# The last pair's short step is scored before the loop's last value products, and ScalarE's last table load moves behind a copy

## The chip, the cores and the metric

The kernel runs on one Trainium2 chip, on all 8 of its cores. Each core computes one of the 8 batch elements by itself; nothing passes between them. The metric is the device time in microseconds (us) of the slowest core, as the median of 3 runs.

## The reference

x is [8, 512, 128] in fp32, so a core has 512 rows of 128.

```python
x = x + 0.5 * ffn(layernorm(x), w_gate, w_up, w_down)      # 128 -> 384 -> 128, silu(gate) * up, int8-scaled weights
x = x + attention(layernorm(x))                            # its own layernorm (gamma, beta) inside
x = x + 0.5 * ffn(layernorm(x), w_gate, w_up, w_down)      # the same weights once more

# attention: 16 heads of 64, causal
q, k, v = split(xn @ w_qkv.T);  q = q * 64 ** -0.5
sim = where(causal, -max, q @ k.T);  attn = softmax(sim - max(sim))
out = (attn @ v) @ w_out.T + b_out
```

## The kernel before, in words

The kernel is written by hand for each engine: every engine has its own list of instructions in program order, and semaphores tie the lists together. An engine never passes an instruction that waits. So the order in which an engine's part of the code is written is the order in which it works.

The 512 rows are four tiles of 128. Two tiles are a chunk: chunk 0 is tiles 0 and 1, chunk 1 is tiles 2 and 3. The three stages are the first feed-forward network, the attention and the second feed-forward network. Both networks work by chunks; the second takes chunk 1 first (in the code `a = CHUNKS` is chunk 1 and `b` is chunk 0).

The attention works by pairs of heads, `n` from 0 to 7, and `LAST` is 7. A pair has three steps, `s = 3n, 3n+1, 3n+2`, one per set of query tiles (`STEP_TILES`). In pairs 0 to 6 the short tiles 0 and 1 come first, then tile 3, then tile 2. The last pair has another order: step 21 is tile 3 (512 keys), step 22 is tile 2 (384 keys), and step 23 is tiles 0 and 1 (128 and 256 keys). A step uses slot `s % 3` of the PSUM banks and of the buffers in SBUF.

One step passes through these hands; h is the head of the pair, 0 or 1:

- `scores(s)`, TensorE (the trace's PE), L745: query times key into the slot's two banks. It waits until the slot's former contents have been copied out.
- `maxima(s, h)`, VectorE (DVE), L523: adds the mask and takes the row maximum.
- `exponentials(s, h)`, ScalarE (ACT), L350: exp with the row sum.
- `recips(s, h)`, VectorE, L529, then `normalise(s)`, GpSimd (POOL), L280: one over the sum, times the probabilities.
- `transpose_probs(s)`, TensorE, L758: waits for both heads' probabilities.
- `copy_probs(s)`: half of the result is copied to SBUF by ScalarE (L357) and half by VectorE (L534).
- `step_values(s)`, TensorE, L798: value products. In the pairs of the loop the three steps' products are issued together by `pair_values(n)`.
- `copy_output` (L366) and `copy_last_output` (L370), ScalarE: the attention output of a pair goes to SBUF. `outputs` (L817) on TensorE multiplies it by its part of w_out.

Behind the loop stands an end that is laid out step by step. For each chunk c, PSUM `b_sum[c]` collects four things: the residual by a product with the identity (`residual(c)`, L643), the output product of pair 6 (`outputs(LAST - 1, c)`), and that of pair 7 (`outputs(LAST, c)`). The layernorm of the second network reads the sum from PSUM: statistics on VectorE (L434, L440, L445), the power on GpSimd (L243), the normalised tile on VectorE (L455). Then TensorE transposes it (`ffn_input`, L630) and the network starts (L648, L688). Chunk 1 is closed by steps 21 and 22, chunk 0 by step 23.

ScalarE holds one set of function tables. The loop uses Exp, the second network uses Silu; `load_table(ACT.Silu)` (L299) puts the load and a one-element use of it where it is written.

Of the kernel before, what the change touches and what calls it, by code (L numbers as in the profile page):

```python
# [36 lines left out]
def build_program(nc):  # L37
# [10 lines left out]
    with ctx:  # L48
# [248 lines left out]
        def _(act):  # L297
            def load_table(func):
                act.activation(table[:, :], minus_half[:, 0:1], func)  # L299
# [46 lines left out]
            def exponentials(s, h):  # L346
                act.wait_ge(maxima_ready, 2 * s + h + 1)
                for i in range(len(tiles_of(s))):
                    cols = block_cols(s, i)
                    last = act.activation(prob[h][:, s % SLOTS, cols], b_s[s % SLOTS][h][:, cols], ACT.Exp, bias=stat(negm, s, i, h),  # L350
                                          scale=-1.0, accum_out=stat(rsum, s, i, h))
                last.then_inc(exps_ready, 1)

            def copy_probs(s):
                blocks = 2 * cols_of(s) // P
                act.wait_ge(probsT_done, s + 1)
                act.activation(pt[:, s % SLOTS, 0:blocks, 0:DH],  # L357
                               b_s[s % SLOTS][0][:, 0:blocks * DH].rearrange("p (b q) -> p b q", q=DH), ACT.Copy).then_inc(pt_ready[0], 1)
# [5 lines left out]
            def copy_output(n):  # L364
                act.wait_ge(pv_done, n + 1)
                act.activation(o_sb[n % 2][:, :], b_o[:, :], ACT.Copy).then_inc(o_ready, 1)  # L366

            def copy_last_output(c):
                act.wait_ge(pv_done, (LAST + 2, LAST + 1)[c])
                act.activation(chunk(o_sb[LAST % 2], c), b_last[c], ACT.Copy).then_inc(o_ready, 1)  # L370
# [19 lines left out]
            for n in range(LAST):  # L390
                for s in range(3 * n, 3 * n + 3):
                    copy_probs(s)
                exponentials(3 * n + 3, 0)
                exponentials(3 * n + 3, 1)
                exponentials(3 * n + 4, 0)
                exponentials(3 * n + 4, 1)
                copy_output(n)
                if n == LAST - 1:
                    break
                exponentials(3 * n + 5, 0)  # L400
                exponentials(3 * n + 5, 1)
                if n + 2 < PAIRS:
                    copy_queries(n + 2)
                if n in (0, 2):
                    qk_weights_hi({0: 2, 2: 3}[n])
            copy_probs(3 * LAST)
            exponentials(3 * LAST + 2, 0)
            copy_probs(3 * LAST + 1)
            exponentials(3 * LAST + 2, 1)
            load_table(ACT.Silu)  # L410
            copy_last_output(1)
            copy_probs(3 * LAST + 2)
            copy_last_output(0)
            a, b = CHUNKS, CHUNKS + 1
            copy_sum(a)
# [9 lines left out]
        def _(dve):  # L425
# [92 lines left out]
            def maxima(s, h):  # L518
                if h == 0:
                    dve.wait_ge(scores_done, s + 1)  # L520
                for i, q in enumerate(tiles_of(s)):
                    tile = b_s[s % SLOTS][h][:, block_cols(s, i)]
                    last = dve.tensor_tensor_reduce(tile, tile, mask[:, SEQ - P * (q + 1):], scale=-1.0, scalar=-MASKED,  # L523
                                                    op0=ALU.add, op1=ALU.min, accum_out=stat(negm, s, i, h))
                last.then_inc(maxima_ready, 1)

            def recips(s, h):
                dve.wait_ge(exps_ready, 2 * s + h + 1)
                dve.reciprocal(stats_of(rrec, s, h), stats_of(rsum, s, h)).then_inc(recips_ready, 1)  # L529
# [62 lines left out]
            maxima(3 * LAST + 1, 1)  # L592
            recips(3 * LAST, 1)
            recips(3 * LAST + 1, 0)
            recips(3 * LAST + 1, 1)
            maxima(3 * LAST + 2, 0)
            maxima(3 * LAST + 2, 1)
            copy_probs(3 * LAST)
            copy_probs(3 * LAST + 1)
# [22 lines left out]
        def _(pe):  # L622
# [102 lines left out]
            def scores(s):  # L725
                n = s // 3
                if s == 0:
                    pe.wait_ge(early_q_ready, 1)
                    pe.wait_ge(early_k_ready, 1)
                elif s == 1:  # L730
                    pe.wait_ge(early_q_ready, 2)
                    pe.wait_ge(early_k_ready, 2)
                elif s == 3:
                    pe.wait_ge(early_q_ready, 3)
                    pe.wait_ge(early_k_ready, 3)
                elif s % 3 == 0:
                    pe.wait_ge(queries_copied, n - 1)
                    pe.wait_ge(keys_copied, n - 1)
                if s >= SLOTS:

                    for ready in pt_ready:
                        pe.wait_ge(ready, s - SLOTS + 1)
                for i, q in enumerate(tiles_of(s)):
                    for h in range(2):
                        last = pe.matmul(b_s[s % SLOTS][h][:, block_cols(s, i)], q_sb[n % 2][half(h), q * P:(q + 1) * P],  # L745
                                         k_sb[n % 2][half(h), 0:(q + 1) * P], start=True, stop=True)
                last.then_inc(scores_done, 1)
# [54 lines left out]
            def pair_values(n):  # L802
                if n == 0:
                    pe.wait_ge(early_v_ready, QT)
                elif n <= VROUNDS:
                    pe.wait_ge(values_copied, n)
                else:
                    pe.wait_ge(out_added, n)
                for i in range(3):
                    tiles = tiles_of(3 * n + i)  # L810
                    last = step_values(3 * n + i, b_o[:, tiles[0] * P:(tiles[-1] + 1) * P], i == 0, i == 2)
                last.then_inc(pv_done, 1)
# [40 lines left out]
            for n in range(LAST):  # L853
                for s in range(3 * n, 3 * n + 3):
                    transpose_probs(s)
                scores(3 * n + 3)
                scores(3 * n + 4)
                if n == LAST - 1:
                    break
                scores(3 * n + 5)  # L860
                pair_values(n)
                if n + 2 < PAIRS:
                    keys(n + 2)
                pair_outputs(n)
                if n + 2 < PAIRS:
                    queries(n + 2)
                if n < VROUNDS:
                    values(n)
            pair_values(LAST - 1)
            scores(3 * LAST + 2)  # L870


            transpose_probs(3 * LAST)
            pe.wait_ge(out_added, LAST - 1)
# [6 lines left out]
            transpose_probs(3 * LAST + 2)  # L881
            pe.wait_ge(o_ready, LAST + 1)
            outputs(LAST, 1, b_sum[1], stop=True).then_inc(out_done, 1)
            residual(0)
            step_values(3 * LAST + 2, b_last[0], True, True).then_inc(pv_done, 1)
            outputs(LAST - 1, 0, b_sum[0])
            pe.wait_ge(o_ready, LAST + 2)
            outputs(LAST, 0, b_sum[0], stop=True).then_inc(out_done, 1)
# [39 lines left out]
```

## Time and profile before

| | |
|---|---|
| median of 3 runs | 110.29 us (110.22 to 110.33) |
| the profiled execution: its own time | 110.36 us |
| the profiled execution: span of the slowest core | 108.5 us |
| spans of the 8 cores | 107.8 to 108.5 us |
| granted TensorE clock, every core | 1.00 |

The span runs from the first to the last instruction on the core; the time of an execution also holds what lies around it, here 1.9 us. All times on the axis below are us from the start of the span of the slowest core, core 6. The end of the attention that the change touches lies between about 86 and 98.5 us, and the second network fills the rest.

### The profile page before, as it was taken

To read this page: it belongs to the slowest core of one execution; us is meant where nothing else is said; L and a number is where in the kernel's file an instruction comes from. 1 tells how busy PE (TensorE), PEld (TensorE's weight loads), DVE (VectorE), ACT (ScalarE), POOL (GpSimd) and SP (SyncE) were. 2 spreads that over 40 slices of the span, in tenths; PEclk is the share of its full clock that TensorE was granted. 3 is DMA by queue.
4 is the path that set the end of the run, shared out by engine and by line. 5 is a ranking of instruction groups with operands and counts; after the bars stand their busy time and mean duration, and the time that the engine had idled before them with its cause. 6 is when DMAs were issued, how large, how long until landed. Compare 5 with 4: busy or idle time off the path is not lost.

```text
span 108.5 us, 2730 instructions; the slowest of 8 cores (107.8 to 108.5 us)
## 1 busy us (share of the span) xinstructions
PE 101.8 (94%) x996; PEld 73.0 (67%) x998; DVE 76.6 (71%) x284; ACT 70.5 (65%) x205; POOL 48.0 (44%) x91
## 2 busy tenths in 40 slices
PE   5999959999999999999999999999999999998990
PEld 2359845534867668785868776688687687766890
DVE  0486673995796599579759965976995788258651
ACT  5116825589789569666955975596696688932530
POOL 6326026729819714900873292068049044622000
PEclk9999999999999999999999999999999999999999
DMA  2889910000000000000000000000000000000002
GB/s 54 183 268 240 311 80 0 0 3 0 9 0 3 6 0 0 0 6 0 0 6 0 3 0 0 6 0 0 6 0 0 3 6 0 0 6 0 0 0 97
DMA packets 2317, 3.52 MB, mean 32 GB/s; under 512 B 384, under 2 KB 1408, under 8 KB 2304
## 3 DMA queue, kind: packets, MB, share of 16 engines
q1 hardware_dynamic: 2304, 3.34, 10.8%
q8 instruction: 8, 0.13, 0.5%
q14 instruction: 5, 0.04, 0.1%
HBM read 3.08 MB, written 0.26 MB: 31 GB/s over the span
## 4 chain that ended last, share of the span: by engine, by line
PE 76%; ACT 10%; DVE 8%; POOL 2%; issue 2%; ACTq 0%; POOLq 0%; DVEq 0%
PE bank L745 16%; PE bank L798 13%; PE bank L758 10%; PE bank L624 6%; PE bank L635 5%; ACT prob L350 5%; PE bank L817 5%; PE bank L648 5%; PE bank L688 4%; PE bank L626 3%; PE bank L625 3%; PE bank L723 3%; PE bank L630 2%; POOL rstd L243 1%; DVE xn L455 1%
## 5 line engine op out<-in xcount | busy, mean ns | idle before, releaser
L280 POOL TENSOR_SCALAR prob<-prob,rrec 128x128 f32<-128x128 f32 (+2 forms) x64 | 32.7, 532 | 34.1 <-DVE rrec L529 34.1
L350 ACT ACTIVATE prob<-bank,negm 128x128 f32<-128x128 f32 (+2 forms) x64 | 32.9, 531 | 8.9 <-DVE negm L523 8.9
L523 DVE CUSTOM_DVE_ANT_0 bank<-bank,mask 128x128 f32<-128x128 f32 (+2 forms) x64 | 29.6, 514 | 1.2 <-PE bank L745 1.0
L745 PE MATMUL bank<-k,q 64*128 64x128 f32 (+3 forms) x128 | 20.2, 446 | 0.3 <-DVE k L516 0.3
L798 PEld LDWEIGHTS bank<-pt,v 128*64 128x64 f32 x288 | 16.1, 137 | 5.4 <-issue 4.1
L798 PE MATMUL bank<-pt,v 128*64 128x128 f32 (+1 forms) x288 | 19.4, 288 | 0.0
L534 DVE COPY pt<-bank 128x384 f32<-128x384 f32 (+1 forms) x24 | 13.2, 596 | 3.0 <-PE bank L758 3.0
L745 PEld LDWEIGHTS bank<-k,q 64*128 64x128 f32 x128 | 10.9, 186 | 5.0 <-issue 4.3
L357 ACT ACTIVATE pt<-bank 128x384 f32<-128x384 f32 (+1 forms) x24 | 11.8, 528 | 3.4 <-PE bank L758 3.4
L758 PEld LDWEIGHTS bank<-ident,prob 64*128 64x128 f32 x320 | 11.0, 139 | 3.9 <-issue 2.7
L350 ACT ACTIVATION_READ_ACCUMULATOR prob<-bank,negm 128x1 f32 x64 | 13.4, 209 | 0.0
L758 PE MATMUL bank<-ident,prob 64*128 64x64 f32 x320 | 12.5, 226 | 0.0
L529 DVE RECIPROCAL rrec<-rsum 128x1 f32<-128x1 f32 (+1 forms) x48 | 7.7, 160 | 3.8 <-ACT prob L350 2.5
L243 POOL TENSOR_TENSOR rstd<-vareps,minus_half 128x2 f32<-128x2 f32 x6 | 4.2, 696 | 13.3 <-DVE vareps L445 13.3
L817 PE MATMUL bank<-wo,o 128*128 128x128 f32 x64 | 9.5, 288 | 0.3 <-ACT o L370 0.3
L817 PEld LDWEIGHTS bank<-wo,o 128*128 128x128 f32 x64 | 7.9, 191 | 2.2 <-ACT o L366 1.2
L523 DVE DVE_READ_ACCUMULATOR2_ANT negm<- 128x1 f32 x64 | 9.0, 141 | 0.0
L635 PE MATMUL bank<-zero_bf 128*128 128x512 bf16 x14 | 6.1, 599 | 1.4 <-POOL zero_bf L230 1.3
L362 ACT ACTIVATE q<-bank 128x512 f32<-128x512 f32 x6 | 3.6, 599 | 5.4 <-PE bank L626 5.4
L539 DVE COPY k<-bank 128x512 f32<-128x512 f32 x6 | 4.2, 692 | 4.2 <-PE bank L626 4.2
L688 PE MATMUL bank<-wdown,h_f 128*128 128x128 f32 x48 | 6.8, 284 | 0.3 <-DVE h_f L468 0.2
L624 PE MATMUL bank<-xa_lo,wqk_hi 128*128 128x512 f32 x14 | 7.0, 498 | 0.0
(72 smaller groups left out, 128.7 us busy)
## 6 DMA issues: line engine op xcount, KB each, us to landing
wqk<-w_qk SPq DMA_DIRECT2D x4, 256.0 KB, 6.5
wffn_i<-w_ffn SPq DMA_DIRECT2D x3, 192.0 KB, 4.8
wv<-w_v SPq DMA_DIRECT2D x2, 256.0 KB, 6.5
wo<-w_o SPq DMA_DIRECT2D x1, 512.0 KB, 8.3
xres<-x SPq DMA_DIRECT2D x2, 128.0 KB, 3.0
out<-xres SPq DMA_DIRECT2D x2, 128.0 KB, 1.7
bout<-b_out SPq DMA_DIRECT2D x1, 128.0 KB, 7.6
vec<-vectors SPq DMA_DIRECT2D x1, 1.0 KB, 4.7
```

What stands on the lines that cost most here:

```text
L280: last = pool.tensor_scalar(cols, cols, stat(rrec, s, i, h), 1.0, ALU.mult, ALU.mult)
L350: last = act.activation(prob[h][:, s % SLOTS, cols], b_s[s % SLOTS][h][:, cols], ACT.Exp, bias=stat(negm, s, i, h), scale=-1.0, accum_out= ...
L357: act.activation(pt[:, s % SLOTS, 0:blocks, 0:DH], b_s[s % SLOTS][0][:, 0:blocks * DH].rearrange("p (b q) -> p b q", q=DH), ACT.Copy).then ...
L523: last = dve.tensor_tensor_reduce(tile, tile, mask[:, SEQ - P * (q + 1):], scale=-1.0, scalar=-MASKED, op0=ALU.add, op1=ALU.min, accum_out ...
L534: dve.tensor_copy(pt[:, s % SLOTS, 0:blocks, DH:], b_s[s % SLOTS][1][:, 0:blocks * DH].rearrange("p (b q) -> p b q", q=DH)).then_inc(pt_re ...
L624: pe.matmul(dst, lhs[0], rhs[1], start=start, stop=False)
L635: pe.matmul(into[:, :], zero_bf[:, 0:P], zero_bf[:, :], start=True, stop=True)
L688: last = pe.matmul(b_down[f][c][:, t * P:(t + 1) * P], h_f[:, i, t * P:(t + 1) * P], wdown[:, j * P:(j + 1) * P], start=(j, t) == (0, 0), ...
L745: last = pe.matmul(b_s[s % SLOTS][h][:, block_cols(s, i)], q_sb[n % 2][half(h), q * P:(q + 1) * P], k_sb[n % 2][half(h), 0:(q + 1) * P], s ...
L758: last = pe.transpose(b_s[s % SLOTS][part][:, at:at + DH], prob[h][rows, s % SLOTS, b * P:(b + 1) * P], ident[rows, rows])
L798: last = pe.matmul(into[half(h), dst], v_sb[:, g, kt, head * DH:(head + 1) * DH], turned.rearrange("p b q -> p (b q)"), start=start and kt ...
L817: last = pe.matmul(into[:, t * P:(t + 1) * P], o_sb[n % 2][:, q * P:(q + 1) * P], wo[:, n, :], start=start and t == 0, stop=stop and t == ...
```

## The change

Three moves, and nothing is added or removed:

1. `scores(23)` on TensorE goes ahead of `pair_values(6)`. With it `exponentials(23, 0)` on ScalarE goes ahead of `copy_output(6)`, and `maxima(23, 0)` on VectorE goes ahead of `recips(22, 1)`.
2. `exponentials(23, 1)` keeps its place between `copy_probs(21)` and `copy_probs(22)` roughly: where head 0 of step 23 stood, head 1 now stands. The table load of Silu goes from before `copy_last_output(1)` to behind `copy_probs(23)`.
3. `step_values(23)` on TensorE goes ahead of `residual(0)`.

```diff
@@ ScalarE
                 exponentials(3 * n + 4, 1)
+                if n == LAST - 1:
+                    exponentials(3 * LAST + 2, 0)
                 copy_output(n)
...
             copy_probs(3 * LAST)
-            exponentials(3 * LAST + 2, 0)
+            exponentials(3 * LAST + 2, 1)
             copy_probs(3 * LAST + 1)
-            exponentials(3 * LAST + 2, 1)
-            load_table(ACT.Silu)
             copy_last_output(1)
             copy_probs(3 * LAST + 2)
+            load_table(ACT.Silu)
             copy_last_output(0)
@@ VectorE
             recips(3 * LAST + 1, 0)
+            maxima(3 * LAST + 2, 0)
             recips(3 * LAST + 1, 1)
-            maxima(3 * LAST + 2, 0)
             maxima(3 * LAST + 2, 1)
@@ TensorE
                 scores(3 * n + 4)
+                scores(3 * n + 5)
+                pair_values(n)
                 if n == LAST - 1:
                     break
-                scores(3 * n + 5)
-                pair_values(n)
...
-            pair_values(LAST - 1)
-            scores(3 * LAST + 2)
...
+            step_values(3 * LAST + 2, b_last[0], True, True).then_inc(pv_done, 1)
             residual(0)
-            step_values(3 * LAST + 2, b_last[0], True, True).then_inc(pv_done, 1)
```

ScalarE from the last two exponentials of step 22 on. In a row stand the line, the operation, what it writes from what it reads, and the size. `o` is written by the output copies, `pt` by the probability copies, and `table` is the one-element use behind the table load. Before:

```order
L350 ACTIVATE prob,rsum<-bank,negm 128x384 x2
L366 ACTIVATE o<-bank 128x512
L357 ACTIVATE pt<-bank 128x8x64
L350 ACTIVATE prob,rsum<-bank,negm 128x128
L350 ACTIVATE prob,rsum<-bank,negm 128x256
L357 ACTIVATE pt<-bank 128x6x64
L350 ACTIVATE prob,rsum<-bank,negm 128x128
L350 ACTIVATE prob,rsum<-bank,negm 128x256
L299 ACT_TABLE_LOAD
L299 ACTIVATE table<-minus_half 128x1
L370 ACTIVATE o<-bank 128x256
L357 ACTIVATE pt<-bank 128x6x64
```

And the same stretch of ScalarE in the changed kernel:

```order
L350 ACTIVATE prob,rsum<-bank,negm 128x384 x2
L350 ACTIVATE prob,rsum<-bank,negm 128x128
L350 ACTIVATE prob,rsum<-bank,negm 128x256
L366 ACTIVATE o<-bank 128x512
L357 ACTIVATE pt<-bank 128x8x64
L350 ACTIVATE prob,rsum<-bank,negm 128x128
L350 ACTIVATE prob,rsum<-bank,negm 128x256
L357 ACTIVATE pt<-bank 128x6x64
L370 ACTIVATE o<-bank 128x256
L357 ACTIVATE pt<-bank 128x6x64
L299 ACT_TABLE_LOAD
L299 ACTIVATE table<-minus_half 128x1
```

The output copy of pair 6 and the first probability copy now stand behind one more pair of exponentials, and the two copies in front of which the table load stood come ahead of it.

TensorE from the loop's last scores to the last output products (`bank<-k,q` are scores, `bank<-pt,v` value products, `bank<-ident,prob` transposes, `bank<-wo,o` output products, `bank<-xres,ident` the residual). Before:

```order
L745 MATMUL bank<-k,q 128x384 x2
L798 MATMUL bank<-pt,v 64x256 x2
L798 MATMUL bank<-pt,v 64x128 x16
L745 MATMUL bank<-k,q 128x128 x2
L745 MATMUL bank<-k,q 128x256 x2
L758 MATMUL bank<-ident,prob 128x64 x16
...
L817 MATMUL bank<-wo,o 128x128 x2
L643 MATMUL bank<-xres,ident 128x256
L798 MATMUL bank<-pt,v 64x256 x2
L798 MATMUL bank<-pt,v 64x128 x2
L817 MATMUL bank<-wo,o 128x128 x4
```

The same places of TensorE in the changed kernel, where every line number is one higher:

```order
L746 MATMUL bank<-k,q 128x384 x2
L746 MATMUL bank<-k,q 128x128 x2
L746 MATMUL bank<-k,q 128x256 x2
L799 MATMUL bank<-pt,v 64x256 x2
L799 MATMUL bank<-pt,v 64x128 x16
L759 MATMUL bank<-ident,prob 128x64 x16
...
L818 MATMUL bank<-wo,o 128x128 x2
L799 MATMUL bank<-pt,v 64x256 x2
L799 MATMUL bank<-pt,v 64x128 x2
L644 MATMUL bank<-xres,ident 128x256
L818 MATMUL bank<-wo,o 128x128 x4
```

The four scores of step 23 moved over the eighteen value products of pair 6, and the residual of chunk 0 moved behind the four value products of step 23. The trace counts two records for an fp32 product of this list and one for a transpose.

## Rows read from the trace of the kernel before

**Rows 1.** The page: busy time by engine, and the last chain by engine

```profile
PE 101.8 (94%) x996; PEld 73.0 (67%) x998; DVE 76.6 (71%) x284; ACT 70.5 (65%) x205; POOL 48.0 (44%) x91
PE 76%; ACT 10%; DVE 8%; POOL 2%; issue 2%; ACTq 0%; POOLq 0%; DVEq 0%
```

**Rows 2.** The chain that ended last, 90.6 to 95.1 us: start, duration, what

```profile
90.69 0.60 ACT pt L357
91.28 0.81 ACT prob L350 x4
92.09 0.38 ACT pt L357
92.47 0.81 ACT prob L350 x4
...
93.30 1.28 ACT L299
...
94.80 0.28 ACT o L370
```

**Rows 3.** Timeline of TensorE, 86 to 101 us: start, duration, engine, line, form, count, idle before

```profile
86.90 2.40 PE L798 MATMUL bank<-pt,v 128*64 128x256 f32 x36
89.23 0.93 PE L745 MATMUL bank<-k,q 64*128 64x128 f32 x8
89.99 0.66 PE L758 MATMUL bank<-ident,prob 64*128 64x64 f32 x16
...
91.21 0.59 PE L758 MATMUL bank<-ident,prob 64*128 64x64 f32 x12
91.72 0.71 PE L817 MATMUL bank<-wo,o 128*128 128x128 f32 x4
92.36 1.75 PE L798 MATMUL bank<-pt,v 128*64 128x128 f32 x28
94.04 0.81 PE L758 MATMUL bank<-ident,prob 64*128 64x64 f32 x12
95.12 0.71 PE L817 MATMUL bank<-wo,o 128*128 128x128 f32 x4 [0.27 <-ACT o L370]
95.67 0.60 PE L643 MATMUL bank<-xres,ident 128*128 128x256 f32 x2
96.20 0.87 PE L798 MATMUL bank<-pt,v 128*64 128x256 f32 x8
97.00 1.27 PE L817 MATMUL bank<-wo,o 128*128 128x128 f32 x8
98.46 0.44 PE L630 MATMUL bank<-ident,xn 128*128 128x128 f32 x2 [0.19 <-DVE xn L455]
...
100.90 0.43 PE L630 MATMUL bank<-ident,xn 128*128 128x128 f32 x2
```

**Rows 4.** Timeline of ScalarE, 89 to 98 us

```profile
89.61 0.61 ACT L366 ACTIVATE o<-bank 128x512 f32<-128x512 f32 x1
...
94.70 0.37 ACT L370 ACTIVATE o<-bank 128x256 f32<-128x256 f32 x1
94.97 0.48 ACT L357 ACTIVATE pt<-bank 128x384 f32<-128x384 f32 x1
```

**Rows 5.** Timeline of VectorE, 88 to 102 us

```profile
89.20 0.16 DVE L529 RECIPROCAL rrec<-rsum 128x1 f32<-128x1 f32 x1 [0.36 <-ACT prob L350]
...
90.20 0.30 DVE L523 CUSTOM_DVE_ANT_0 bank<-bank,mask 128x128 f32<-128x128 f32 x1 [0.27 <-PE bank L745]
...
90.80 0.14 DVE L523 DVE_READ_ACCUMULATOR2_ANT negm<- 128x1 f32 x1
...
92.50 0.15 DVE L529 RECIPROCAL rrec<-rsum 128x2 f32<-128x2 f32 x1
...
100.10 0.73 DVE L455 TENSOR_SCALAR xn<-bank,bnmv,rstd 128x128 f32<-128x128 f32 x2 [0.33 <-POOL rstd L243]
```

**Rows 6.** Timeline of GpSimd, 88 to 95 us

```profile
92.75 1.65 POOL L280 TENSOR_SCALAR prob<-prob,rrec 128x128 f32<-128x128 f32 x4 [1.87 <-DVE rrec L529]
```

## The prediction, written before the changed kernel ran

> **What bounds the kernel now.** I read the page first. TensorE is busy for 94% of the span and holds 76% of the chain that ended last [rows 1]. For most of the span only less TensorE work would help, and this change removes none. So the question is where TensorE waits for another engine in the stretch that the change touches.
>
> For that I read the chain that ended last between 90 and 96 us. From 90.69 us it leaves TensorE and runs through ScalarE: a probability copy (step 21), exponentials (step 23, head 0), a copy (22), exponentials (23, head 1), then the table load from 93.30 us for 1.28 us, its one-element use, and the output copy [rows 2]. Only then does TensorE come back, with the output product of pair 7 for chunk 1, at 95.12 us and after a wait marked with 0.27 us [rows 3].
>
> The timeline of TensorE shows what that output copy really depended on. The value products of steps 21 and 22 run from 92.36 for 1.75 us, so their result stood at 94.11. The copy began at 94.70 [rows 3, 4]. Nothing but the ScalarE queue, the table load in it, lies between. From 95.12 us on, the chain is fixed: output product, layernorm of chunk 1, its transposes at 98.46, the second network. Whatever brings the product at 95.12 forward brings the end forward, as far as the rest follows.
>
> **The change, step by step.** The handover from one engine to the next is taken as 0.05 us: the copy at 94.70 takes 0.37, and the product starts at 95.12 [rows 3, 4].
>
> Scores of step 23 ahead of the values of pair 6. TensorE's work is the same, in another order. The values take 2.33 us (86.90 to 89.23) and the scores 0.76 (89.23 to 89.99) [rows 3]. Their bank was copied out before the scores of step 22, so nothing new is waited for. Now the scores run from 86.9 to about 87.7, the values to about 90.0, and the transposes of step 21 start at 89.99 as before. What it costs to go from scores to values to transposes and not from values to scores to transposes no row shows by itself; the bounds are 0.2 either way (the starts of neighbours in rows 3 fall up to 0.1 ahead of the modelled end of the one before, twice). I take 0.
>
> VectorE. The maxima of (23, 0) waited for TensorE until 90.20; from there to the end of the last accumulator read is 0.74 us (90.80 + 0.14) [rows 5]. Now they may start behind the reciprocal at 89.20, at 89.3, and are ready at 90.04. Behind them in VectorE's queue waits the reciprocal of (22, 1), some 0.2 us later than before; GpSimd, which needs it, is then still at work on (22, 0), so that costs nothing. If GpSimd were free, it would cost those 0.2 us on the transposes of step 22.
>
> ScalarE up to 93.2 us. The exponentials of (23, 0) start at 90.1, not at 91.2. They take 0.81 from end to end [rows 2] and 0.1 more from idle: 91.0. A copy overlaps the instruction before it by 0.1 (0.48 alone, 0.38 in the chain) [rows 2, 4], so the output copy of pair 6, at 89.61 before, ends at 91.5 instead of 90.2. The copy of step 21 ends at 92.0 (0.60 less 0.1), the exponentials of (23, 1) at 92.8, the copy of step 22 at 93.2. Three products wait for these, and each has its start before as the measure [rows 3]: the output product of pair 6 at 91.72 (0.2 of slack), the values of step 21 at 92.36 (0.3), the values of step 22 at 93.32 (16 of 28 records into 1.68 us; 0.1). All three hold, the last one barely. So TensorE arrives at 94.04 as before.
>
> Transposes of step 23. Before they took 0.81 us, where twelve equal ones at 91.21 took 0.59, with the next instruction 0.51 behind their start [rows 3]. They were held by GpSimd, which normalised from 92.75 to 94.40 [rows 6]; that followed VectorE's reciprocal at 92.50 [rows 5]. Now VectorE has its maxima behind it early, and its copy of step 22 waits only for the transposes that end at 91.80. The reciprocal comes at about 92.3, GpSimd ends at 94.2, and the transposes leave TensorE free at 94.04 + 0.51 = 94.55. If GpSimd gains nothing, it is 94.40 + 0.05 + 0.26 = 94.71.
>
> Output copy without the table load. It starts at 94.11 + 0.05 = 94.16, ends at 94.53, and the product of pair 7 starts at 94.58, at 94.71 in the worse case. Before it was 95.12. **The gain there is 0.54 us, or 0.41.** This is the term that pays.
>
> Table load behind the copy of step 23. That copy waits for the transposes (end 94.63) and runs from 94.68 to 95.18. The load goes behind it. From load to next copy took 1.40 us (93.30 to 94.70) [rows 2, 4], so the last output copy starts at 96.6 and its product may start at 96.6 + 0.37 + 0.05 = 97.0. What covers it: TensorE does the product of pair 7 (0.55, to 95.13), waits for the copies until 95.3, does the values of step 23 (0.80, 96.1), the residual (0.53, 96.6) and the product of pair 6 for chunk 0 (0.55, 97.2) [rows 3]. Slack 0.2. Without that cover the load would sit on the path for its whole 1.4 us.
>
> Values of step 23 ahead of the residual. In time order alone the values free ScalarE's copy 0.5 us sooner and the residual fills TensorE during it; before, TensorE had the residual there while the copy was long done. It is worth nothing by itself, but it gives the last output copy a result at 96.1, so that only the load holds it.
>
> Rest. The product of pair 7 for chunk 0 ends at 97.2 + 0.72 = 97.9. The transposes of chunk 1 want to start at 98.46 - 0.54 = 97.92: just free. But the sum of chunk 0 moves only from 98.27 to 97.9, by 0.37, so its layernorm moves by 0.37. Its transposes started at 100.90, directly behind the normalised tile that ended at 100.83, and show no wait [rows 3, 5]: both sides arrived together. Here up to 0.17 us may come back; the product behind these transposes waits for VectorE anyway, so I count 0.04.
>
> Sum: 0.54 - 0.04 = 0.50 us. The profiled execution took 110.36 us by itself (span 108.5), which gives 109.86; it lies 0.07 above the median of the three runs, so the median to expect is **109.8 us**. With 0.41 and 0.17 it is a gain of 0.24 and 110.05; with 0.2 from the new order of scores and values on top of 0.54 it is 109.55.
>
> **The rivals.**
>
> Given back at chunk 0 (A). The gain at 95.12 is there, but chunk 0 follows by less and becomes the last wait of the second network: GpSimd stays at 94.40, the copy of step 23 and the load move by 0.2, the last output copy ends at 97.2 and the sum at 98.0. Then chunk 0 gains 0.27 to 0.3, and the time is about 110.0. For it speaks that the transposes of chunk 0 had no slack; against it that behind them come a product that waited for VectorE and long products of TensorE's own.
>
> ScalarE's crowded queue (B). The output copy of pair 6 and two probability copies now stand behind exponentials that wait for VectorE. If those start 0.3 us later than I have it, the values of step 22 start 0.2 late, and so does all behind them: 110.0. At 0.65 late the whole gain is gone: 110.3. For it: a slack of 0.1 only. Against: the exponentials start as soon as the maxima are ready, and nothing in VectorE's queue ahead of those waits past 89.20.
>
> The table load takes longer than its row when a product waits behind it (C, the other side). Place: the last output copy. It decides from the point where the product of pair 7 for chunk 0 starts after 97.9, that is from a load-to-copy time of 1.40 + 0.9 = 2.3 us; up to then it costs less than the change gains. If the load brought its own length once more (1.40 + 1.28 = 2.68), the copy would end at 98.25, the product start at 98.3, and the transposes of chunk 1 follow 0.74 later at 99.04 instead of 98.46: 0.58 slower, 110.9. The row speaks against it: there the one-element use and the copy followed at once, 1.40 us from load to copy [rows 2, 4].
>
> The Trainium skill, "ScalarE: Activation LUTs", section "What ACT_TABLE_LOAD costs", says just that: about 1283 ns for the load and about 1380 ns of drain on top, some 2.66 us for each switch to another set. By that rule rival C would be the outcome; the load of 1.28 us agrees with the trace, and the drain does not show in it, since the chain has the output copy 1.40 us behind the load's start.
>
> That nothing changes because TensorE is 94% busy anyway is no rival of its own: the 0.27 us marked, and the 0.2 in the transposes, are waits inside that 94%, since the modelled ends of products fill such holes.
>
> **How the numbers follow.** Forecast (gain 0.4 to 0.75): 0.58. A (0.2 to 0.4): 0.25. B (from 0.3 down to a small loss): 0.12. C: 0.05. The predicted time is the forecast's, 109.8. The range takes in the forecast and most of A, 109.55 to 110.15, 0.83 together. A measurement here can tell about 0.2%, 0.22 us, so faster means below 110.07. That is all of the forecast, most of A and a little of B: 0.77. The same: the rest of A and most of B, 0.16. Slower: C and the tail of B, 0.07.
>
> **What would show each step.** In the profile after: the scores of step 23 directly behind those of step 22, before 88 us; the transposes of step 21 still at 90.0; the output product of pair 6 at 91.7 and the values of steps 21 and 22 at 92.4, unbroken for 1.75 us; transposes of step 23 in about 0.6 us; the product of pair 7 at 94.6 with the output copy done at 94.5; the load at 95.2 and the last output copy at 96.6, ahead of its need; the transposes of chunk 1 at 97.9 and those of chunk 0 at 100.4 to 100.5; a span of 108.0. Wrong would be: a wait of TensorE for a ScalarE copy at 91.7 or 93.3 (B), more than 1.5 us from load to copy (C), or the transposes of chunk 0 moved by clearly less than those of chunk 1 and the end with them (A).

## The result

The changed kernel takes 109.79 us (median of 20 runs), the kernel before 110.31 us (median of 20 runs beside it). The ratio is 0.9955, with a 95% interval from 0.9947 to 0.9964: 0.50 us faster, between 0.40 and 0.58. Forecast was 0.50 against the median, 109.8.

First the page of the profile after. The span of the slowest core, core 6 again, is 108.0 us and was 108.5.

```profile
PE 101.7 (94%) x998; PEld 73.2 (68%) x998; DVE 76.7 (71%) x284; ACT 70.6 (65%) x205; POOL 48.2 (45%) x91
PE 74%; DVE 11%; ACT 6%; POOL 6%; issue 2%; ACTq 0%; POOLq 0%; DVEq 0%
```

The busy times are those of before within 0.2 us [rows 1]. What changed is the chain: ScalarE's share of it fell from 10% to 6%, while VectorE's and GpSimd's rose. The busy share could not have shown this; the chain does.

The timeline of TensorE after, from the end of the scores on (start, duration, line, form, number of records):

```profile
87.44 2.40 PE L799 MATMUL bank<-pt,v 128*64 128x256 f32 x36
89.78 0.71 PE L759 MATMUL bank<-ident,prob 64*128 64x64 f32 x16
...
91.05 0.59 PE L759 MATMUL bank<-ident,prob 64*128 64x64 f32 x12
91.57 0.71 PE L818 MATMUL bank<-wo,o 128*128 128x128 f32 x4
92.21 1.75 PE L799 MATMUL bank<-pt,v 128*64 128x128 f32 x28
93.89 0.60 PE L759 MATMUL bank<-ident,prob 64*128 64x64 f32 x12
94.44 0.71 PE L818 MATMUL bank<-wo,o 128*128 128x128 f32 x4
95.24 0.87 PE L799 MATMUL bank<-pt,v 128*64 128x256 f32 x8
96.04 0.70 PE L644 MATMUL bank<-xres,ident 128*128 128x256 f32 x2
96.57 1.05 PE L818 MATMUL bank<-wo,o 128*128 128x128 f32 x8
97.78 0.44 PE L631 MATMUL bank<-ident,xn 128*128 128x128 f32 x2 [0.15 <-DVE xn L456]
...
100.24 0.44 PE L631 MATMUL bank<-ident,xn 128*128 128x128 f32 x2
```

Against [rows 3]: the transposes of step 23 take 0.60 us and not 0.81, and the output product of pair 7 for chunk 1 starts at 94.44, without the marked wait, and not at 95.12. This execution was 0.11 us ahead already at 84 us, before anything that was changed (the transposes ahead of the last scores of the loop start at 83.71, before at 83.82), so the product gained 0.57 us. Everything behind keeps it: the transposes of chunk 1 are 0.68 earlier on the axis, those of chunk 0 0.66, which is 0.57 and 0.55 when the 0.11 is taken off.

ScalarE after, in its new order:

```profile
89.92 0.37 ACT L350 ACTIVATE prob<-bank,negm 128x128 f32<-128x128 f32 x1 [0.30 <-DVE negm L524]
...
90.73 0.60 ACT L366 ACTIVATE o<-bank 128x512 f32<-128x512 f32 x1
91.21 0.61 ACT L357 ACTIVATE pt<-bank 128x512 f32<-128x512 f32 x1
...
92.48 0.52 ACT L357 ACTIVATE pt<-bank 128x384 f32<-128x384 f32 x1
94.00 0.39 ACT L370 ACTIVATE o<-bank 128x256 f32<-128x256 f32 x1 [1.00 <-PE bank L799]
94.53 0.49 ACT L357 ACTIVATE pt<-bank 128x384 f32<-128x384 f32 x1
95.04 1.28 ACT L299 ACT_TABLE_LOAD   x1
...
96.44 0.37 ACT L370 ACTIVATE o<-bank 128x256 f32<-128x256 f32 x1
```

The output copy that started at 94.70 [rows 4] starts at 94.00, and what it waits for is now TensorE's product and no longer ScalarE's own queue. The load sits at 95.04, and the copy behind it starts 1.40 us later, as before.

VectorE's reciprocal of step 23, head 0, and GpSimd's normalising of step 23:

```profile
92.15 0.15 DVE L530 RECIPROCAL rrec<-rsum 128x2 f32<-128x2 f32 x1
```

```profile
92.40 1.63 POOL L280 TENSOR_SCALAR prob<-prob,rrec 128x128 f32<-128x128 f32 x4 [1.62 <-DVE rrec L530]
```

They stood at 92.50 and 92.75 [rows 5, 6]. GpSimd ends at 94.03 and was at 94.40.

### The profile page after: what moved, and what is told of

It is laid out like the page before. It is cut to its first block, busy times and chain, and to the rows that moved or that the text cites. A ratio compares the mean times of both kernels' runs of the same rounds, so it can differ in the third digit from the quotient of the medians.

```text
span 108.0 us, 2732 instructions; the slowest of 8 cores (107.3 to 108.0 us)
## 1 busy us (share of the span) xinstructions
PE 101.7 (94%) x998; PEld 73.2 (68%) x998; DVE 76.7 (71%) x284; ACT 70.6 (65%) x205; POOL 48.2 (45%) x91
## 4 chain that ended last, share of the span: by engine, by line
PE 74%; DVE 11%; ACT 6%; POOL 6%; issue 2%; ACTq 0%; POOLq 0%; DVEq 0%
PE bank L799 14%; PE bank L746 14%; PE bank L759 10%; PE bank L818 6%; PE bank L636 6%; PE bank L625 5%; PE bank L649 5%; PE bank L689 4%; ACT prob L350 4%; POOL prob L280 4%; PE bank L627 3%; PE bank L626 3%; DVE bank L524 3%; PE bank L631 2%; POOL rstd L243 1%
## 5 line engine op out<-in xcount | busy, mean ns | idle before, releaser
L636 PE MATMUL bank<-zero_bf 128*128 128x512 bf16 x16 | 6.7, 574 | 1.3 <-POOL zero_bf L230 1.3
```

The source lines that it names most:

```text
L636: pe.matmul(into[:, :], zero_bf[:, 0:P], zero_bf[:, :], start=True, stop=True)
```

## The experiments

Times of two executions can't be laid side by side without an anchor, since the start of the attention wanders (in e11 these scores start at 84.56, in the changed kernel at 85.09). The table therefore gives, beside the timed ratio, the time from the start of the loop's last scores (at 85.19 before, 85.09 after) to the start of the output product of pair 7 for chunk 1, both in the profile of the same run. By this later anchor the changed kernel gains 0.58 where the one above gave 0.57. Gains are against the kernel before; the gain in us is (1 - ratio) times 110.3.

| kernel | ratio, 95% interval | gain, us | scores to product, us | gain there |
|---|---|---|---|---|
| before | 1 | | 9.93 | |
| the change | 0.9955 (0.9947 to 0.9964) | 0.50 | 9.35 | 0.58 |
| e1 load only | 0.9963 (0.9951 to 0.9976) | 0.41 | 9.58 | 0.35 |
| e2 scores only | 0.9984 (0.9976 to 0.9993) | 0.18 | 9.76 | 0.17 |
| e3 residual back | 0.9948 (0.9936 to 0.9960) | 0.57 | 9.35 | 0.58 |
| e4 TensorE order only | 0.9990 (0.9982 to 0.9998) | 0.11 | 9.87 | 0.06 |
| e5 second load | 1.0059 (1.0047 to 1.0072) | -0.65 | 9.36 | 0.57 |
| e6 ScalarE delay | 0.9995 (0.9985 to 1.0005) | 0.06 | 9.84 | 0.09 |
| e7 residual 1 early | 0.9950 (0.9937 to 0.9963) | 0.55 | 9.40 | 0.53 |
| e8 and output copy first | 0.9959 (0.9947 to 0.9971) | 0.45 | 9.40 | 0.53 |
| e9 e7, copies and reciprocal | 0.9947 (0.9935 to 0.9959) | 0.58 | 9.41 | 0.52 |
| e10 the same, residual 1 in place | 0.9952 (0.9939 to 0.9966) | 0.53 | 9.41 | 0.52 |
| e11 e7 and reciprocal | 0.9939 (0.9917 to 0.9960) | 0.67 | 9.33 | 0.60 |
| e12 e11 and VectorE copies both | 0.9931 (0.9914 to 0.9949) | 0.76 | 9.22 | 0.71 |

### e1: the table load alone

```diff
-            load_table(ACT.Silu)
             copy_last_output(1)
             copy_probs(3 * LAST + 2)
+            load_table(ACT.Silu)
             copy_last_output(0)
```

> The kernel before, with only the table load moved behind the copy of step 23. My account: the load alone brings the output product of pair 7 forward by 0.4 us (copy of its input at 94.15 and not 94.70), because the transposes of step 23 still wait for GpSimd until 94.40 and so end at about 94.85; ratio 0.9963, and the transposes of step 23 still take 0.8 us. Rival (the load is all of it): 0.55 us like the whole change, ratio 0.995. Rival (the early scores are all of it, the load would have been hidden): nothing, ratio 1.000.

It measured 0.9963. TensorE in its profile:

```profile
93.94 0.81 PE L758 MATMUL bank<-ident,prob 64*128 64x64 f32 x12
94.67 0.71 PE L817 MATMUL bank<-wo,o 128*128 128x128 f32 x4
```

The output copy has lost the load in front of it, but the transposes take 0.81 us as before, and the product follows them. Its GpSimd row gives the reason: it normalises from 92.64 to 94.29, as late as before.

```profile
92.64 1.65 POOL L280 TENSOR_SCALAR prob<-prob,rrec 128x128 f32<-128x128 f32 x4 [1.86 <-DVE rrec L529]
```

So by the traces the load is the larger part and not the whole (0.35 of 0.58). The timing alone would not part the two, since the intervals of e1 and of the changed kernel overlap. It does rule out the rival in which the load would have been hidden anyway.

### e2: the early scores alone

The changed kernel with the table load ahead of the output copy again, and the residual of chunk 0 ahead of the values (against the changed kernel):

```diff
             copy_probs(3 * LAST + 1)
+            load_table(ACT.Silu)
             copy_last_output(1)
             copy_probs(3 * LAST + 2)
-            load_table(ACT.Silu)
             copy_last_output(0)
...
+            residual(0)
             step_values(3 * LAST + 2, b_last[0], True, True).then_inc(pv_done, 1)
-            residual(0)
```

> The whole change less the table load and the residual: scores, maxima and exponentials of step 23 are early, the load stands ahead of the output copy as before. My account: the load starts 0.3 us earlier, after the copy of step 22, ends at about 94.3 on the axis of after, and the output product of pair 7 starts at 94.8, 0.15 to 0.2 us earlier than before; ratio 0.9983. Rival (early scores are worth nothing by themselves): 1.000. Rival (the early scores carry the gain): 0.9955.

It measured 0.9984. The two rows of TensorE and those of ScalarE:

```profile
93.87 0.59 PE L759 MATMUL bank<-ident,prob 64*128 64x64 f32 x12
94.82 0.71 PE L818 MATMUL bank<-wo,o 128*128 128x128 f32 x4 [0.36 <-ACT o L370]
```

```profile
93.00 1.28 ACT L299 ACT_TABLE_LOAD   x1
...
94.40 0.37 ACT L370 ACTIVATE o<-bank 128x256 f32<-128x256 f32 x1
```

This is the mirror of e1: the transposes are free of GpSimd (0.59 us), and the product waits for ScalarE, whose load stands in the way. Two waits ended at nearly the same point, one on ScalarE and one on GpSimd; each move removes one, and the second is then what is left. What e2 gains comes through ScalarE, whose queue reaches the load 0.17 us earlier against the anchor (93.00 here, 93.30 before). The two gains in the traces, 0.35 and 0.17, add to nearly the whole (0.58); the timed ones, 0.41 and 0.18, do so within their intervals (0.50).

### e3: the residual of chunk 0 back

```diff
+            residual(0)
             step_values(3 * LAST + 2, b_last[0], True, True).then_inc(pv_done, 1)
-            residual(0)
```

> The changed kernel with the residual of chunk 0 ahead of the values of step 23 again. My account: no difference from the changed kernel, ratio to before 0.9955; the residual fills the 0.25 us in which the values wait for their copies, and the last output copy is held by the table load either way until 96.4. Rival (the values first are part of the gain, because they free the last output copy): 0.1 to 0.3 us of the gain is lost, ratio 0.997 to 0.998.

It measured 0.9948, in the interval of the changed kernel, and 9.35 us to the product like it. The third move of the change is worth nothing that can be measured here.

It does change the row of eight output products for chunk 0, which is 1.27 us long before [rows 3] and in e3, and 1.05 in the changed kernel. The trace lists the weight loads of TensorE apart from its products (PEld; the page above has 998 of each). Those of this row, before:

```profile
97.00 1.08 PEld L817 LDWEIGHTS bank<-wo,o 128*128 128x128 f32 x8 [0.17 <-issue]
```

And in the changed kernel:

```profile
96.36 1.08 PEld L818 LDWEIGHTS bank<-wo,o 128*128 128x128 f32 x8
```

Before, and in e3, the row follows value products: its first load starts only with its first product, and about 0.1 us goes there. In the changed kernel it follows the residual, and the load starts 0.21 ahead of the product. The other 0.1 is a wait inside the row: before, the fifth load starts at 97.55, 0.22 behind the fourth where the others follow by 0.11, because the last output copy ends at 97.49. All the same the sum of chunk 0 ends 12.50 us behind the last scores in e3 and 12.53 in the changed kernel.

### e4: only TensorE's order

```diff
@@ TensorE, kernel before
                 scores(3 * n + 4)
+                scores(3 * n + 5)
+                pair_values(n)
                 if n == LAST - 1:
                     break
-                scores(3 * n + 5)
-                pair_values(n)
...
-            pair_values(LAST - 1)
-            scores(3 * LAST + 2)
```

> The kernel before, with only TensorE's scores of step 23 ahead of the values of pair 6; ScalarE and VectorE keep their order. It prices the handover between kinds of products. My account: 0.05 us or less either way, ratio 1.000, as the transposes of step 21 start within 0.05 us of their old time. Rival (going from scores straight to scores saves a handover): 0.1 to 0.2 us faster, ratio 0.9985. Rival (the output copy of pair 6, which now comes 0.3 us later, delays ScalarE's chain): slower by 0.1 us or more.

It measured 0.9990, 0.11 us faster, with an interval from 0.02 to 0.20. By the median that is the first rival; the interval still holds my 0.05 or less. The trace decides at the transposes of step 21, which I had within 0.05 us of their old time and which start 0.11 earlier:

```profile
85.06 2.43 PE L745 MATMUL bank<-k,q 64*128 64x512 f32 x16
87.42 2.40 PE L798 MATMUL bank<-pt,v 128*64 128x256 f32 x36
89.75 0.71 PE L758 MATMUL bank<-ident,prob 64*128 64x64 f32 x16
```

Three steps of scores in one go take 2.36 us to the next start. Before they took 1.71 (85.19 to 86.90) and 0.76 apart [rows 3], 2.47 together; the values take 2.33 in both. The transposes of step 21 therefore start 4.69 us behind the first scores and not 4.80. Of the 0.11, 0.05 is given back at once, since these transposes now stand behind the values: they take 0.64 us to the next start (89.75 to 90.39) and took 0.59 before [rows 3]. The other 0.06 arrives at the product. ScalarE's copy of step 21 waits for the transposes and carries it there.

The weight loads of TensorE (PEld) show where the 0.11 lies. Before, the scores of step 23 stood behind the values:

```profile
89.23 0.53 PEld L745 LDWEIGHTS bank<-k,q 64*128 64x128 f32 x8 [0.17 <-issue]
```

The first load starts at 89.23 together with its product, and the next products follow after 0.21 us, at 89.44. In e4, behind the scores of step 22, the same two starts are 0.11 apart (86.64 and 86.75), and the gaps after them are equal in both orders. So the first product behind value products pays about 0.1 us more. In the new order it is a transpose that stands there, and it pays 0.05: its first gap is 0.11 us and the others are 0.06. What in the engine causes it is not shown.

e4 also says what frees GpSimd. Its row for head 1 of step 23:

```profile
93.38 0.82 POOL L280 TENSOR_SCALAR prob<-prob,rrec 128x128 f32<-128x128 f32 x2 [0.18 <-DVE rrec L529]
```

With the scores alone early, GpSimd starts head 0 as early as in the changed kernel (92.38), but waits for the reciprocal of head 1, which waits for ScalarE's exponentials. It ends at 94.20, and the transposes of step 23 still take 0.80 us.

### e5: a second table load

```diff
             copy_probs(3 * LAST + 2)
+            act.activation(spare[:, :], minus_half[:, 0:1], ACT.Gelu)
             load_table(ACT.Silu)
             copy_last_output(0)
```

> The changed kernel with one more table load (Gelu) and one-element use ahead of the Silu load, so the stretch from load to output copy is 1.4 to 1.5 us longer. My account: the load is covered for 0.2 us only, the rest comes out one for one; the last output copy starts at 97.9 and not 96.4, its product at 98.35 and not 97.1, the transposes of chunk 1 behind it at about 99.0 and not 97.8; 1.1 us slower than the changed kernel, 0.6 us slower than the kernel before, ratio 1.0055. Rival (chunk 0 has slack of more than 1 us, so the load's length is free): ratio stays at 0.9955.

It measured 1.0059. ScalarE and TensorE:

```profile
94.93 1.28 ACT L414 ACT_TABLE_LOAD   x1
...
96.43 1.28 ACT L300 ACT_TABLE_LOAD   x1
...
97.84 0.37 ACT L371 ACTIVATE o<-bank 128x256 f32<-128x256 f32 x1
```

```profile
98.25 0.71 PE L820 MATMUL bank<-wo,o 128*128 128x128 f32 x4 [1.18 <-ACT o L371]
98.80 0.38 PE L633 MATMUL bank<-ident,xn 128*128 128x128 f32 x2
```

The second load makes the stretch 1.50 us longer (94.93 to 96.43), the kernel 1.15 us slower than the changed one. So chunk 0 covers about 0.35 us more than the one load. The product's start at 98.25 is held by ScalarE (1.18 marked), and chunk 1's transposes stand behind it in TensorE's queue although their input was ready long before. Rival C was priced from this mechanism; its length of load is what does not occur. From load to copy it is 1.40 us in the changed kernel, as it was before.

The Trainium skill, "ScalarE: Activation LUTs", section "What ACT_TABLE_LOAD costs", gives 1283 ns for the load and about 1380 ns of drain besides. With the 1.28 us of the rows here it agrees; the drain shows in no run, since even two switches of sets back to back take 1.50 us from the start of one load to that of the next, the one-element use between them included.

### e6: 0.5 us more in ScalarE's queue

```diff
                     exponentials(3 * LAST + 2, 0)
+                    act.activation(spare[:, :], mask[:, :], ACT.Copy)
                 copy_output(n)
```

> The changed kernel with one more copy of 128x512 on ScalarE (0.5 us in its queue) ahead of the output copy of pair 6. It prices the slack that my account gives ScalarE's queue. My account: slack 0.2 us at the output product of pair 6 (its input ready at 91.35, used at 91.57) and at the values of step 22, so 0.3 us comes out at the end; ratio to before 0.998. Rival (no slack): 0.5 us, ratio 1.000. Rival (the queue is off the path): nothing, 0.9955.

It measured 0.9995: 0.44 us of the gain is gone (0.49 in the traces) and not 0.3. TensorE, first the products:

```profile
91.70 0.71 PE L820 MATMUL bank<-wo,o 128*128 128x128 f32 x4 [0.26 <-ACT o L367]
92.34 1.91 PE L801 MATMUL bank<-pt,v 128*64 128x128 f32 x28
94.18 0.59 PE L761 MATMUL bank<-ident,prob 64*128 64x64 f32 x12
```

And the weight loads of the values:

```profile
92.34 0.85 PEld L801 LDWEIGHTS bank<-pt,v 128*64 128x64 f32 x16
93.37 0.63 PEld L801 LDWEIGHTS bank<-pt,v 128*64 128x64 f32 x12 [0.18 <-ACT pt L358]
```

The output product of pair 6 starts 0.85 us behind the start of the transposes of step 22 (at 90.85) and not 0.52: 0.33 lost, as expected. But the values behind it take 1.84 us to the next start and not 1.68, another 0.16, because ScalarE's copy of step 22 is late as well. It ended at 93.32, and by the products alone TensorE would have wanted it just then (16 of 28 records, 92.34 + 0.96 = 93.30). The weight loads want it earlier: the wait for the copy stands in TensorE's list ahead of the load, and a load runs ahead of its product. Where nothing holds them (before, e9, e12), the first load of step 22 starts 0.82 us behind the first product of the row. Here that is 93.16, and it started at 93.37, 0.05 behind the copy: 0.21 late, of which 0.16 came out at the end of the row. So rival B's mechanism is real, and its price is higher than I gave it. In the changed kernel this load starts at 93.06, 0.85 behind the first product. It is 0.03 late, and the row still takes 1.68 us.

### e7 and e8: the residual of chunk 1 earlier

e7 has the residual of chunk 0 back as e3, and:

```diff
-            transpose_probs(3 * LAST)
             pe.wait_ge(out_added, LAST - 1)
             residual(1)
+            transpose_probs(3 * LAST)
             transpose_probs(3 * LAST + 1)
```

> The changed kernel with the residual of chunk 0 back in its old place, and the residual of chunk 1 ahead of the transposes of step 21 and not between those of steps 21 and 22. TensorE does the same work. My account: a change from scores or transposes (64 rows) to full-height products and back costs about 0.1 us, as the early scores showed; one such pair less, so 0.08 us faster than the changed kernel, ratio to before 0.9945. Rival (the transposes come later and their copies with them, and ScalarE is the next bound): no gain or slower than the changed kernel by 0.1.

e8 has `copy_output(n)` ahead of `exponentials(3 * LAST + 2, 0)` besides.

> As the run before, with ScalarE's output copy of pair 6 ahead of the exponentials of step 23, head 0. My account: ScalarE has both done at the same time in either order, the output product of pair 6 loses a wait if it had one, and GpSimd still waits for VectorE; same as the run before, ratio to before 0.9945. Rival (the early exponentials are what lets GpSimd start early): 0.1 to 0.2 us slower than the run before.

They measured 0.9950 and 0.9959, with intervals that overlap each other's and the changed kernel's. TensorE in e7:

```profile
90.39 1.09 PE L759 MATMUL bank<-ident,prob 64*128 64x64 f32 x28
91.40 0.71 PE L818 MATMUL bank<-wo,o 128*128 128x128 f32 x4
92.04 1.87 PE L799 MATMUL bank<-pt,v 128*64 128x128 f32 x28
93.84 0.70 PE L759 MATMUL bank<-ident,prob 64*128 64x64 f32 x12
```

From the end of pair 6's values to the output product it is 1.64 us (89.76 to 91.40), in the changed kernel 1.79 (89.78 to 91.57). So TensorE did win 0.15 us with the same work. That fits the Trainium skill, "TensorEngine Tiling (Array Packing)", section "Key Properties", by which a change of tiling mode drains the engine: there is one change less in this order. The rows agree: from the start of the last transposes of step 21 to that of the residual it is 0.16 us in the changed kernel, and 0.06 between two transposes. But the values give back 0.12 (1.80 to the next start and not 1.68) and the transposes 0.08: the rival's outcome. ScalarE's copy of step 22, which still ends at 92.98, is next: the first weight load of step 22 starts at 93.03, 0.99 behind the row's first product and not 0.82. GpSimd stands behind it.

e8 asked whether the early exponentials of head 0 are what lets GpSimd start early. They are not: it takes 9.40 us to the product like e7, and GpSimd starts 7.39 us behind the last scores in both.

### e9 to e12: taking the next waits away

e9 is e7 with ScalarE's copy of step 22 ahead of the exponentials and VectorE's reciprocal early. e10 is the same with the residual of chunk 1 in its old place.

```diff
@@ ScalarE
-            exponentials(3 * LAST + 2, 1)
             copy_probs(3 * LAST + 1)
+            exponentials(3 * LAST + 2, 1)
@@ VectorE
+            recips(3 * LAST + 2, 0)
             copy_probs(3 * LAST)
             copy_probs(3 * LAST + 1)
-            recips(3 * LAST + 2, 0)
```

> The run with the residual of chunk 1 ahead of the transposes of step 21, and in it two more moves: ScalarE copies step 22 before it does the exponentials of step 23, head 1, and VectorE does the reciprocal of step 23, head 0, before its copies of steps 21 and 22. My account: there the 0.12 us that TensorE won were lost in the values of steps 21 and 22 (1.80 us to the next start and not 1.68), which waited for ScalarE's copy of step 22. With the copy first, they take 1.68 again, and GpSimd still ends at about 94.0; output product of pair 7 at 94.3, 0.15 us faster than the changed kernel, ratio to before 0.9935 to 0.994. Rival (the exponentials come late and GpSimd holds the transposes of step 23): no gain, 0.995, with those transposes at 0.8 us.

> The same two moves on ScalarE and VectorE, without the move of the residual of chunk 1, which stands between the transposes of steps 21 and 22 as in the changed kernel. My account: TensorE is busy without a gap up to the output product of pair 7, so nothing changes against the changed kernel, ratio 0.995. Rival (the two moves do the work by themselves): 0.1 to 0.2 us faster, 0.9935.

They measured 0.9947 and 0.9952. In e9, TensorE and GpSimd:

```profile
92.04 1.75 PE L799 MATMUL bank<-pt,v 128*64 128x128 f32 x28
93.72 0.82 PE L759 MATMUL bank<-ident,prob 64*128 64x64 f32 x12
```

```profile
93.27 0.82 POOL L280 TENSOR_SCALAR prob<-prob,rrec 128x128 f32<-128x128 f32 x2 [1.33 <-DVE rrec L530]
```

The values are whole again (1.68 to the next start), and the transposes take 0.82: GpSimd ends at 94.09 and is the wait. I had that end right (94.0) and its effect wrong: the second half of the transposes needs all of head 1 and can't start before it. It is the rival that I had put beside it. e10 was expected to be like the changed kernel and is, by the timing; in its trace the product comes 0.06 us later, since its transposes too wait for GpSimd (0.68 us long, GpSimd ends at 94.11).

e11 is e7 with only the reciprocal early. e12 gives ScalarE's half of the copy of step 22 to VectorE besides:

```diff
@@ ScalarE, e12
             exponentials(3 * LAST + 2, 1)
-            copy_probs(3 * LAST + 1)
             copy_last_output(1)
@@ VectorE, e12
             copy_probs(3 * LAST)
             copy_probs(3 * LAST + 1)
+            dve.wait_ge(pt_ready[0], s)     # s = 3 * LAST + 1
+            dve.tensor_copy(pt[:, s % SLOTS, 0:blocks, 0:DH], ...).then_inc(pt_ready[0], 1)
             recips(3 * LAST + 2, 1)
```

> The run with the residual of chunk 1 early, and only VectorE's reciprocal of step 23, head 0, moved ahead of its copies; ScalarE does the exponentials of head 1 ahead of the copy of step 22 again. My account: GpSimd ends at 93.7 and no longer holds the transposes of step 23 (0.6 us and not 0.7), but the values of step 22 still wait 0.1 us for ScalarE's copy; output product of pair 7 at 94.35, 0.05 to 0.1 us faster than the changed kernel, ratio to before 0.994 to 0.995. Rival (GpSimd was not what held them): transposes still at 0.7, no gain.

> As the run before, and VectorE, which is idle there, makes both halves of the copy of step 22, so ScalarE's queue is 0.4 us shorter. My account: now neither wait is left; values of steps 21 and 22 take 1.68 us, transposes of step 23 take 0.6, output product of pair 7 at 94.25, 0.2 us faster than the changed kernel, ratio to before 0.993 to 0.9935. Rival (two copies in a row on VectorE end later than one on each engine): the values of step 22 wait as before or longer, ratio 0.995 or above.

They measured 0.9939 and 0.9931, with wider intervals than the others. In e11 the transposes of step 23 are down to 0.59 us, so GpSimd was what held them, but the values still take 1.79 to the next start: 9.33 us to the product, 0.02 less than the changed kernel, where 0.05 to 0.1 was expected. TensorE in e12:

```profile
92.44 1.75 PE L803 MATMUL bank<-pt,v 128*64 128x128 f32 x28
94.12 0.59 PE L763 MATMUL bank<-ident,prob 64*128 64x64 f32 x12
94.68 0.71 PE L822 MATMUL bank<-wo,o 128*128 128x128 f32 x4
```

Both waits are gone: 1.68 and 0.56 us from start to start. Scores to product take 9.22 us, 0.13 less than in the changed kernel: the 0.15 that e7 won on TensorE is now nearly all kept. e12 is the fastest kernel of this study by its median ratio, 0.76 us below the kernel before. In its one profile it is 0.12 us ahead of the changed kernel up to VectorE's last instruction; the timing does not part the two, since their intervals touch (0.9914 to 0.9949 and 0.9947 to 0.9964).

## Why the prediction came out, and where its steps did not

- **The table load was the wait that ended last.** Shown by e1 (0.41 us by itself) and by e2 (with the load in its old place the product waits 0.36 again). I had put it at 0.41 with GpSimd late and 0.54 in all; 0.35 and 0.58 in the traces.
- **GpSimd's hold on the transposes goes with the early scores, maxima and exponentials of step 23.** Shown by e1 and e2 together: 0.81 us with all three late, 0.59 with all three early. The prediction put it down to VectorE's queue. That alone is not enough: in e4 GpSimd starts early and then waits for head 1, whose exponentials are late. No run moves the maxima by themselves. GpSimd's start moved by 0.24 against the anchor, forecast 0.2.
- **Handover between kinds of products.** This step failed in size. I took 0, within 0.2 either way; e4 measured 0.11 us at the transposes of step 21, of which 0.06 arrives at the product of pair 7.
- **Chunk 0 follows by 0.37 only.** This step failed. Against the anchor the sum of chunk 0 moved by 0.54 and its transposes by 0.55, and nothing came back of the 0.04 to 0.17 that I had set aside. I read the row of eight records at 97.00, 1.27 us long [rows 3], as pure work. The changed kernel does the same eight in 1.05. So the sum ended at 97.62, which is 97.73 on the axis of before, and not at 97.9, and rival A had nothing to hold on to. About 0.1 of the 0.22 stands at the first product and 0.1 is a wait hidden in the row, as shown under e3.
- **ScalarE's queue has just enough slack.** The order of ends was right: copy of step 22 at 93.00, forecast 93.2 less the 0.11 of the axis. Its price when exceeded was too low (e6: 0.44 and not 0.3), since I took the time at which the values want their copy from the products and not from their weight loads, which stand 0.14 ahead.
- **Values ahead of the residual are worth nothing.** Shown by e3.
- **The table load is covered at its new place.** Right in kind, since the product of pair 7 for chunk 0 showed no wait. The forecast's slack of 0.2 ended at that product. By e5 what counts is the next step, chunk 1's transposes behind it, and up to them the cover is 0.35 us. In e5 these transposes start 0.55 us behind the product; rival C was priced with 0.74, so its 0.58 was about 0.2 too high.

Handover (0.06 more) and what was kept back for chunk 0 (0.04) are smaller than the difference that the timing resolves, so that 109.8 was met is partly luck: the traces say 0.57 at the product and the timing 0.50 with an interval of 0.1 on either side.

## What to carry to other kernels

Where a wait ends on an engine's own queue and not on data, find what stands in the queue that nobody waits for, and move it behind the next thing that somebody does; here a table load of 1.4 us went behind two copies. Before counting the gain, look for the second wait that ended nearly as late: e1 and e2 each removed one of two and got their parts. A queue that "just suffices" should be priced by delaying it once, and the moment at which a product wants its input is read from its weight load: a copy that seemed just in time by the products was 0.2 us late for the load.

## What was not expected of the hardware

- Three steps of scores in a row took 2.36 us, apart 2.47, with the same products. The first product behind value products stood 0.21 us ahead of the second, where others stand 0.11; the cause inside the engine is open.
- A residual product between transposes cost 0.15 us more than ahead of them (1.79 and 1.64 us for the same work).
- The value products lost 0.12 us (e7) and 0.16 us (e6) to a copy that ended as the product was due. The weight load, which stands behind the same wait, was due earlier: it started 0.17 and 0.21 us late, 0.05 behind the end of the copy both times.
- Two table loads of different sets back to back took 1.50 us from start to start.
